# A macaron block on one Trainium2 core: h reaches the residual through the identity in the probabilities instead of through additions of its own

## The chip, the core and the metric

The kernel runs on one core of a Trainium2 chip. The core has a matrix engine (PE, TensorE), a vector engine (DVE, VectorE), an activation engine (ACT, ScalarE), a general engine (POOL, GpSimd) and a queue engine (SP, SyncE); each follows its own list of instructions, and they meet through semaphores. The metric is the time of one execution on the device, in microseconds, as the median of several runs.

## What is computed

The input x has 8 batches of 256 channels of 512 positions. The result is x after a feed-forward step, an attention step and a second feed-forward step, each behind a layer norm over the 512 positions:

```python
x = x + 0.5 * ffn(layernorm(x))          # gate, up, silu, down, with truncation to int8
h = layernorm(x)
q = transpose(h, (2, 0, 1))              # position, batch, channel
scores = einsum('lnc,lmc->lnm', q, q) / sqrt(256)
prob = softmax(scores, axis=-1)          # over the 8 batches, for each position
msg = einsum('lnm,lmc->lnc', prob, q)
x = x + (h + transpose(msg, (1, 2, 0)))
x = x + 0.5 * ffn(layernorm(x))
```

The change concerns the one `h +` in the last line but one: x gets h and the message.

## The kernel before

x stays on the chip as 16 tiles of 128 channels x 512 positions (`x_res`), four to a block, four blocks. The feed-forward pass runs block by block: gate and up matmuls for eleven slices of the inner dimension (line 463), silu and product (lines 624, 831), a rounding to integers that goes over ScalarE and VectorE in turn (signs at lines 631 and 658, "doubled" at 822, "ints" at 637 and 646), the down matmul (line 478), the same rounding again, and the addition of half the result to `x_res` (line 852). No scheduler is at work: the order on each engine is the order in which its part of the program is written, and semaphores hold it.

After a block of the first pass, its four tiles are normalised into `h_res` (statistics at 786 and 792 on VectorE, reciprocal deviation at 1080 and 1083 on GpSimd, normalisation at 797 on VectorE). For blocks 0 to 2 this happens in the middle of the next block; for the last block it follows at once, ahead of attention. `add_h` (line 276) then adds each tile of h to `x_res`: GpSimd does it for the blocks 0 to 2 (12 tiles, the last four of them around the last block's normalisation), VectorE for the last block (4 tiles, three ahead of the first masking, one ahead of the first division). The semaphore `h_added` counts the tiles, and VectorE waits for all 16 ahead of the first message addition.

Attention takes 8 steps of 64 positions. The 64 positions of all 8 batches are grouped (line 265: the first two steps partly by GpSimd, partly by VectorE, the later ones by GpSimd alone) into four groups of 128 columns, 16 positions x 8 batches each. For each step:

- PE: scores (line 523), a 128x128 matrix for each group; turning of the values (532); later turning of the probabilities (540) and the messages (550).
- VectorE: `mask_scores` (scale and mask at 952, so that a column meets only its own position; row maximum at 956), `softmax` (reciprocal of the sums at 962, product at 964), `add_messages` (line 973, PSUM to `x_res`), statistics of the new x (984).
- ScalarE: exponentials with their sums (707), copies of the turned values (716) and probabilities (723).

PE runs two steps ahead with the scores: the order in a step k is turned probabilities of k, turned values of k+1, scores of k+2, messages of k. VectorE's is the statistics of k-1, `softmax` of k+1, `mask_scores` of k+2, message addition of k. Around attention PE runs matmuls on the identity whose result nobody reads (`keep_clock`, line 511: 26 ahead of the first scores, 7 behind the last messages). `ident` is a 128x128 identity in float32 that PE uses for turning; GpSimd makes it at the start.

Of the kernel before, what the change touches and what calls it, by code (L numbers as in the profile page):

```python
# [17 lines left out]
ALU = mybir.AluOpType  # L18
# [11 lines left out]
P = 128  # L30
# [12 lines left out]
class Signals:  # L43


    def __init__(self, sem, program):
        self.turned_weight = sem(f"{program}_turned_weight")
        self.weight_ready = sem(f"{program}_weight_ready")
        self.half_ready = sem(f"{program}_half_ready")
        self.row_max = sem(f"{program}_row_max")  # L50
        self.scales_ready = sem(f"{program}_scales_ready")
        self.down_max = sem(f"{program}_down_max")
        self.down_max_all = sem(f"{program}_down_max_all")
        self.down_scale = sem(f"{program}_down_scale")
        self.ln_stats = sem(f"{program}_ln_stats")
        self.step_stats = sem(f"{program}_step_stats")
        self.ln_aggr = sem(f"{program}_ln_aggr")
        self.ln_eps = sem(f"{program}_ln_eps")
        self.ln_rstd = sem(f"{program}_ln_rstd")
        self.ln_done = sem(f"{program}_ln_done")  # L60
        self.turned_x = sem(f"{program}_turned_x")
        self.x_hi = sem(f"{program}_x_hi")
        self.x_lo = sem(f"{program}_x_lo")
        self.gate_ready = sem(f"{program}_gate_ready")
        self.up_ready = sem(f"{program}_up_ready")
        self.silu_done = sem(f"{program}_silu_done")
        self.inter_done = sem(f"{program}_inter_done")
        self.sign_done = sem(f"{program}_sign_done")
        self.doubled = sem(f"{program}_doubled")
        self.int_ready = sem(f"{program}_int_ready")  # L70
        self.q_ready = sem(f"{program}_q_ready")
        self.down_ready = sem(f"{program}_down_ready")
        self.down_copied = sem(f"{program}_down_copied")
        self.block_done = sem(f"{program}_block_done")
        self.h_stats = sem(f"{program}_h_stats")
        self.h_aggr = sem(f"{program}_h_aggr")
        self.h_eps = sem(f"{program}_h_eps")
        self.h_rstd = sem(f"{program}_h_rstd")
        self.h_done = sem(f"{program}_h_done")
        self.h_added = sem(f"{program}_h_added")  # L80
        self.grouped = sem(f"{program}_grouped")
        self.grouped_late = sem(f"{program}_grouped_late")
        self.scores_ready = sem(f"{program}_scores_ready")
        self.masked = sem(f"{program}_masked")
        self.neg_max = sem(f"{program}_neg_max")
        self.exp_done = sem(f"{program}_exp_done")
        self.sum_inv = sem(f"{program}_sum_inv")
        self.probs_ready = sem(f"{program}_probs_ready")
        self.turned_value = sem(f"{program}_turned_value")
        self.value_copied = sem(f"{program}_value_copied")  # L90
        self.turned_prob = sem(f"{program}_turned_prob")
        self.prob_copied = sem(f"{program}_prob_copied")
        self.msg_ready = sem(f"{program}_msg_ready")
        self.msg_added = sem(f"{program}_msg_added")
        self.sign_ready = sem(f"{program}_sign_ready")
        self.checked = sem(f"{program}_checked")
        self.worst_row = sem(f"{program}_worst_row")
        self.worst_all = sem(f"{program}_worst_all")
        self.verdict = sem(f"{program}_verdict")
        self.stored = sem(f"{program}_stored")  # L100
# [11 lines left out]
def macaron(nc, x, w_gate, w_up, w_down, out):  # L112
# [4 lines left out]
    NT = B * CC  # L117
    ST = 512 // P
    NB = NT // ST
# [3 lines left out]
    GR = 4  # L123
# [18 lines left out]
    with ExitStack() as ctx:  # L142
# [7 lines left out]
        x_res = sb("x_res", [P, NT, H], F32)  # L150
# [3 lines left out]
        h_res = stage[:, H0:SLOTS, :]  # L154
# [6 lines left out]
        ident = sb("ident", [P, P], F32)  # L161
# [24 lines left out]
        inv = sb("inv", [P, 2, GR], F32)  # L186
# [8 lines left out]
        probs = [attn(2 + b, 1).rearrange("p a (g k) -> p (a g) k", k=P) for b in range(2)]  # L195
# [72 lines left out]
        def steps_of_attention(eng, attend):  # L268
# [3 lines left out]
                attend(2 * k2 + 1, 1)  # L272
                attend(2 * k2 + 2, 0)
            attend(NK - 3, 1)

        def add_h(eng, s, j, sts):

            for st in sts:
                tile = bass.ds(ST * j + st, 1)
                eng.wait_ge(s.h_done, ST * j + st + 1)  # L280
                eng.tensor_tensor(x_res[:, tile, :], x_res[:, tile, :], h_res[:, tile, :],  # L281
                                  ALU.add).then_inc(s.h_added, 1)


        def read_verdict(m, eng):

# [469 lines left out]
        def vector_program(m, dve):  # L756
            s = m.s
# [201 lines left out]
            def softmax(k, b):  # L959

                dve.wait_ge(s.exp_done, k + 1)
                nc.vector.reciprocal(inv[:, b, :], sums[:, b, :]).then_inc(s.sum_inv, 1)
                dve.wait_ge(s.sum_inv, k + 1)
                nc.vector.tensor_tensor(probs[b][:, :, :], probs[b][:, :, :],
                                        inv[:, b, :].rearrange("p (g a) -> p g a", a=1).broadcast_to([P, GR, P]),
                                        ALU.mult).then_inc(s.probs_ready, 1)

            def add_message(k, c, batches):

# [23 lines left out]
            def attend(k, b):  # L993
                if isinstance(k, int) and k == NK - 3:
                    mask_scores(k + 2, b)
                    softmax(k + 1, 1 - b)
                    add_messages(k, slice(0, B))
                    return
                if not (isinstance(k, int) and k == 0):
                    step_stats(k - 1)  # L1000
                softmax(k + 1, 1 - b)
                mask_scores(k + 2, b)
                if isinstance(k, int) and k == 0:
                    dve.wait_ge(s.h_added, NT)
                add_messages(k, slice(0, B))

            def norm_after_attention():
# [40 lines left out]
            for k in range(2):  # L1048
                for c in range(CC):
                    group_positions(nc.vector, k, k, c, slice(EARLY, B)).then_inc(s.grouped_late, 1)  # L1050
            add_h(nc.vector, s, NB - 1, range(ST - 1))
            dve.wait_ge(mask_made, 2 * B)
            mask_scores(0, 0)
            add_h(nc.vector, s, NB - 1, [ST - 1])
            softmax(0, 0)
            mask_scores(1, 1)
            if m.ternary:
# [15 lines left out]
        def pool_program(m, pool):  # L1073
            s = m.s
# [50 lines left out]
            for j in range(1, NB - 1):  # L1125
                rstd_ln(j + 1)
                rstd_h(j - 1)
                add_h(nc.gpsimd, s, j - 1, range(ST))
                if m.ternary:
                    pool.wait_ge(s.checked, 1 + IT * j)  # L1130
                    clear_last_check_slot()
# [8 lines left out]
            if m.ternary:  # L1140
                pool.wait_ge(s.h_done, NT - ST)
                pool.wait_ge(s.checked, 1 + IT * (NB - 2) + 4)
                group_first_steps()
            add_h(nc.gpsimd, s, NB - 2, range(ST - 1))
            rstd_h(NB - 1)
            add_h(nc.gpsimd, s, NB - 2, [ST - 1])
            if not m.ternary:

                pool.wait_ge(s.h_done, NT)
# [91 lines left out]
```

## Time and profile before

| | before |
|---|---|
| median of 3 runs | 491.05 us (490.99 to 491.8) |
| the profiled execution, time | 491.1 us |
| the profiled execution, span of the trace | 489.4 us |
| PE busy | 472.1 us, 96% |
| ACT busy | 349.1 us, 71% |
| DVE busy | 309.1 us, 63% |
| POOL busy | 90.5 us, 18% |
| PE's share of the chain that ended last | 92% |
| granted TensorE clock, mean of the execution | 0.99 |

The shares are averages over stages with different limits. The first feed-forward pass fills the span up to about 221 us, attention the next 60 us, the second pass the rest. "Chain" is the chain of work that ended last, followed back from the last instruction of the execution: each piece is what the next piece waited for. "Granted clock" is the share of TensorE's full speed (2.4 GHz) that was granted in a stretch: 1.00 is 2.4 GHz, 0.50 is 1.2 GHz, a value between them is a mean over both.

### The profile page before, as it was taken

The page shows a single profiled execution, that of the slowest core. Times are in us where ns is not written, and L with a number is a line of the kernel's source. Part 1 is how long each engine was busy: PE and PEld are TensorE (multiplying, and loading weights), DVE is VectorE, ACT ScalarE, POOL GpSimd, SP SyncE. Part 2 cuts the span into 40 slices and gives each one's busy share as a digit, 9 for nine tenths or more (in the row PEclk, how much of TensorE's full clock was granted, in tenths as well). Part 3 has the DMA queues.
Part 4 walks back from the last instruction along what each step waited for, and adds up shares of the span by engine and source line. Part 5 has one row for each costly group of instructions (what it writes and reads, how often), then busy time and mean ns, then how long its engine had stood idle before and what let it go on. Part 6 is the DMA issues. An engine that isn't in the chain of part 4 may idle for free.

```text
span 489.4 us, 7674 instructions
## 1 busy us (share of the span) xinstructions
PE 472.1 (96%) x2422; PEld 296.3 (61%) x2422; DVE 309.1 (63%) x629; ACT 349.1 (71%) x640; POOL 90.5 (18%) x150
## 2 busy tenths in 40 slices
PE   7999999999999999996999899999999999999994
PEld 4666646565566565642999656656565566656551
DVE  5456658777777857669587964555555654554434
ACT  4888777888787878874466557686667676766665
POOL 4331801432152302055221101000100010000000
PEclk9999999999999999999899999999999999999998
DMA  8991421231032200000000000002000200020002
GB/s 292 356 329 61 152 80 45 64 85 41 22 83 67 59 1 0 1 1 1 1 0 1 1 2 0 1 0 87 1 2 0 86 1 0 0 87 0 0 2 90
DMA packets 22323, 25.73 MB, mean 53 GB/s; under 512 B 2448, under 2 KB 12688, under 8 KB 22288
## 3 DMA queue, kind: packets, MB, share of 16 engines
q1 hardware_dynamic: 22288, 25.30, 16.2%
q8 instruction: 17, 0.28, 0.2%
q14 instruction: 18, 0.15, 0.1%
HBM read 21.10 MB, written 4.19 MB: 52 GB/s over the span
## 4 chain that ended last, share of the span: by engine, by line
PE 92%; DVE 4%; ACT 2%; issue 1%; POOL 0%; ACTq 0%; POOLq 0%; DVEq 0%
PE bank L463 64%; PE bank L478 14%; PE bank L523 3%; PE bank L396 2%; PE bank L550 2%; PE bank L375 1%; PE bank L532 1%; PE bank L511 1%; DVE doubled L822 1%; DVE x_res L852 1%; PE bank L540 1%; ACT stage L707 1%; PE bank L417 1%; DVE h_st L786 0%; DVE stage L797 0%
## 5 line engine op out<-in xcount | busy, mean ns | idle before, releaser
L831 DVE SCALAR_TENSOR_TENSOR inter<-bank,up_scale,inter 128x512 f32<-128x512 f32 (+1 forms) x88 | 66.0, 750 | 100.6 <-PE bank L463 98.8
L822 DVE SCALAR_TENSOR_TENSOR doubled<-signs,inter 128x512 int16<-128x512 int8 (+1 forms) x120 | 84.8, 707 | 54.3 <-ACT signs L658 28.7
L463 PE MATMUL bank<-t_xhi,t_wup 128*128 128x512 f32 (+1 forms) x348 | 110.7, 439 | 0.0
L463 PE MATMUL bank<-t_xhi,t_wgate 128*128 128x512 f32 (+1 forms) x348 | 97.8, 402 | 0.0
L631 ACT ACTIVATE signs<-inter 128x512 int8<-128x512 f32 (+1 forms) x88 | 55.3, 629 | 52.6 <-DVE inter L831 51.9
L463 PE MATMUL bank<-t_xlo,t_hgate 128*128 128x512 f16 (+1 forms) x348 | 90.2, 382 | 0.0
L463 PE MATMUL bank<-t_xlo,t_hup 128*128 128x512 f16 (+1 forms) x348 | 89.4, 379 | 0.0
L637 ACT ACTIVATE ints<-doubled 128x512 int8<-128x512 int16 (+1 forms) x120 | 75.2, 627 | 16.9 <-DVE doubled L822 16.5
L478 PE MATMUL bank<-t_wdown,stage 128*128 128x512 bf16 (+1 forms) x352 | 77.6, 379 | 0.0
L463 PEld LDWEIGHTS bank<-t_xhi,t_wup 128*128 128x128 f32 (+1 forms) x348 | 64.9, 186 | 20.5
L624 ACT ACTIVATE inter<-bank,silu_scale 128x512 f32<-128x512 f32 (+1 forms) x88 | 60.0, 682 | 19.7 <-PE bank L463 16.8
L463 PEld LDWEIGHTS bank<-t_xhi,t_wgate 128*128 128x128 f32 (+1 forms) x348 | 63.7, 186 | 15.4
L463 PEld LDWEIGHTS bank<-t_xlo,t_hup 128*128 128x128 f16 (+1 forms) x348 | 34.2, 100 | 40.6 <-issue 1.6
L478 PEld LDWEIGHTS bank<-t_wdown,stage 128*128 128x128 bf16 (+1 forms) x352 | 34.0, 98 | 40.9 <-ACT stage L646 1.3
L646 ACT ACTIVATE stage<-ints 128x512 bf16<-128x512 int8 (+1 forms) x88 | 55.5, 631 | 2.9
L463 PEld LDWEIGHTS bank<-t_xlo,t_hgate 128*128 128x128 f16 (+1 forms) x348 | 28.5, 101 | 43.8 <-issue 21.5
L1080 POOL TENSOR_TENSOR ln_ve<-ln_mv,eps 128x1 f32<-128x1 f32 (+1 forms) x21 | 7.2, 341 | 174.8 <-DVE ln_mv L769 174.8
L656 ACT ACTIVATE inter<-bank,down_scale 128x512 f32<-128x512 f32 x32 | 21.9, 683 | 12.8 <-PE bank L478 12.7
L281 POOL TENSOR_TENSOR x_res<-x_res,stage 128x512 f32<-128x512 f32 x12 | 20.5, 1718 | 24.7 <-DVE stage L797 24.7
L852 DVE SCALAR_TENSOR_TENSOR x_res<-ints,x_res 128x512 f32<-128x512 int8 (+1 forms) x32 | 23.0, 721 | 2.3 <-ACT ints L637 2.0
L860 DVE SCALAR_TENSOR_TENSOR t_sign<-t_sign,scale_col,stage 128x512 int8<-128x512 int8 x33 | 24.2, 732 | 0.0
L804 DVE SCALAR_TENSOR_TENSOR t_xlo<-bank,t_xhi 128x512 f16<-128x512 f32 x32 | 20.4, 682 | 4.2 <-ACT t_xhi L614 4.2
(84 smaller groups left out, 455.6 us busy)
## 6 DMA issues: line engine op xcount, KB each, us to landing
stage<-in_L_ffn_w_gate_dram SPq DMA_DIRECT2D x20, 256.0 KB, 5.1
stage<-in_L_ffn_w_up_dram SPq DMA_DIRECT2D x20, 256.0 KB, 3.5
stage<-in_L_ffn_w_down_dram SPq DMA_DIRECT2D x20, 256.0 KB, 4.3
out_dram<-x_res SPq DMA_DIRECT2D x16, 256.0 KB, 2.1
x_res<-in_L_attn_x_dram SPq DMA_DIRECT2D x3, 1024.0 KB, 9.3
x_res<-in_L_attn_x_dram SPq DMA_DIRECT2D x4, 256.0 KB, 3.2
stage<-in_L_ffn_w_gate_dram SPq DMA_DIRECT2D x2, 192.0 KB, 5.1
stage<-in_L_ffn_w_up_dram SPq DMA_DIRECT2D x2, 192.0 KB, 4.9
```

The source lines that it names most:

```text
L281: eng.tensor_tensor(x_res[:, tile, :], x_res[:, tile, :], h_res[:, tile, :], ALU.add).then_inc(s.h_added, 1)
L463: last = nc.tensor.matmul(to[0:isz[i], 0, :], w[:, k, P * i:P * i + isz[i]], m.xt[part][:, k, :], start=(opens and k == 0), stop=(closes a ...
L478: product = nc.tensor.matmul(bank[DOWN_BANK + st][:, 0, :], m.q[0:isz[i], i, P * st:P * st + P], m.wd[0:isz[i], i, :], start=(i == 0), sto ...
L624: nc.scalar.activation(inter[0:n, i % 2, :], bank[GATE_BANK + i % 2][0:n, 0, :], ACT.Silu, scale=silu_scale[0:n, i:i + 1] if m.ternary els ...
L631: nc.scalar.activation(signs[0:isz[i], i % 2, :], inter[0:isz[i], i % 2, :], ACT.Sign).then_inc(s.sign_done, 1)
L637: nc.scalar.activation(ints[0:n, p, :], doubled[0:n, p, :], ACT.Copy, scale=0.499).then_inc(s.int_ready, 1)
L646: nc.scalar.activation(m.q[0:isz[i], i, :], ints[0:isz[i], i % 2, :], ACT.Copy).then_inc(s.q_ready, 1)
L656: nc.scalar.activation(inter[:, p, :], y, ACT.Identity, scale=down_scale[:, 0:1] if m.ternary else 2 * ACT_SCALE)
L822: nc.vector.scalar_tensor_tensor(doubled[0:n, p, :], signs[0:n, p, :], -0.5, inter[0:n, p, :], ALU.mult, ALU.add).then_inc(s.doubled, 1)
L831: nc.vector.scalar_tensor_tensor(inter[0:n, i % 2, :], bank[UP_BANK + i % 2][0:n, 0, :], up_scale[0:n, i:i + 1] if m.ternary else 2.0, int ...
L852: nc.vector.scalar_tensor_tensor(x_res[:, tile, :], ints[:, p:p + 1, :], 0.5, x_res[:, tile, :], ALU.mult, ALU.add).then_inc(s.block_done, 1)
L860: nc.vector.scalar_tensor_tensor(sign, sign, scale_col[:, bass.ds(slot, 1)], stage[:, CHECK0 + i, :], ALU.mult, ALU.not_equal, accum_out=v ...
```

## The change

The 16 additions of h to `x_res` go, with the function `add_h`, the semaphore `h_added` and VectorE's wait for it. In `softmax` the product of the exponentials with the reciprocal sums was one instruction over 128 x 512 elements, the reciprocals being read as a broadcast operand. It becomes four instructions, one for each group of 128 columns: the exponentials times the reciprocal sum of their row, read as one scalar per partition, plus `ident`. The matrix that PE then turns and multiplies with the values is probabilities plus identity, so that the message that is added to `x_res` holds h as well. The semaphore `probs_ready` is raised by the last of the four.

```diff
-        self.h_added = sem(f"{program}_h_added")
...
-        def add_h(eng, s, j, sts):
-
-            for st in sts:
-                tile = bass.ds(ST * j + st, 1)
-                eng.wait_ge(s.h_done, ST * j + st + 1)
-                eng.tensor_tensor(x_res[:, tile, :], x_res[:, tile, :], h_res[:, tile, :],
-                                  ALU.add).then_inc(s.h_added, 1)
-
...
                 dve.wait_ge(s.sum_inv, k + 1)
-                nc.vector.tensor_tensor(probs[b][:, :, :], probs[b][:, :, :],
-                                        inv[:, b, :].rearrange("p (g a) -> p g a", a=1).broadcast_to([P, GR, P]),
-                                        ALU.mult).then_inc(s.probs_ready, 1)
+                for g in range(GR):
+                    last = nc.vector.scalar_tensor_tensor(probs[b][:, g, :], probs[b][:, g, :], inv[:, b, g:g + 1],
+                                                          ident[:, :], ALU.mult, ALU.add)
+                last.then_inc(s.probs_ready, 1)
...
-                if isinstance(k, int) and k == 0:
-                    dve.wait_ge(s.h_added, NT)
                 add_messages(k, slice(0, B))
...
-            add_h(nc.vector, s, NB - 1, range(ST - 1))
             dve.wait_ge(mask_made, 2 * B)
             mask_scores(0, 0)
-            add_h(nc.vector, s, NB - 1, [ST - 1])
             softmax(0, 0)
             mask_scores(1, 1)
...
                 rstd_h(j - 1)
-                add_h(nc.gpsimd, s, j - 1, range(ST))
...
                 group_first_steps()
-            add_h(nc.gpsimd, s, NB - 2, range(ST - 1))
             rstd_h(NB - 1)
-            add_h(nc.gpsimd, s, NB - 2, [ST - 1])
```

VectorE's instructions between the last block's normalisation and the first two divisions, in the kernel before (`stage` holds h, the groups and the probabilities, `inv` the reciprocal sums):

```order
L797 TENSOR_SCALAR stage<-x_res,h_mv,h_rs 128x512 x4
L265 COPY stage<-stage 128x2x4x16 x4
L281 TENSOR_TENSOR x_res<-x_res,stage 128x512 x3
L952 SCALAR_TENSOR_TENSOR stage<-bank,mask 128x512
L956 TENSOR_REDUCE neg_max<-stage 128x4
L281 TENSOR_TENSOR x_res<-x_res,stage 128x512
L962 RECIPROCAL inv<-sums 128x4
L964 TENSOR_TENSOR stage<-stage,inv 128x512
```

The same place in the changed kernel, whose lines are numbered anew (952 is its reciprocal, 955 the division, 942 and 946 masking and maximum):

```order
L787 TENSOR_SCALAR stage<-x_res,h_mv,h_rs 128x512 x4
L264 COPY stage<-stage 128x2x4x16 x4
L942 SCALAR_TENSOR_TENSOR stage<-bank,mask 128x512
L946 TENSOR_REDUCE neg_max<-stage 128x4
L952 RECIPROCAL inv<-sums 128x4
L955 SCALAR_TENSOR_TENSOR stage<-stage,inv,ident 128x128 x4
```

The four additions (line 281) are gone, and the one product has become four instructions; all else stands in the same order.

GpSimd's instructions from the first groups to the loop that groups the later steps, in the kernel before (`h_ve` and `h_rs` belong to the last block's normalisation):

```order
L265 COPY stage<-stage 128x6x4x16 x4
L281 TENSOR_TENSOR x_res<-x_res,stage 128x512 x3
L1080 TENSOR_TENSOR h_ve<-h_mv,eps 128x2
L1083 TENSOR_TENSOR h_rs<-h_ve,minus_half 128x2
...
L281 TENSOR_TENSOR x_res<-x_res,stage 128x512
L1151 UNCONDITIONAL_BRANCH
```

And in the changed kernel:

```order
L264 COPY stage<-stage 128x6x4x16 x4
L1067 TENSOR_TENSOR h_ve<-h_mv,eps 128x2
L1070 TENSOR_TENSOR h_rs<-h_ve,minus_half 128x2
...
L1070 TENSOR_TENSOR h_rs<-h_ve,minus_half 128x1
L1135 UNCONDITIONAL_BRANCH
```

The three additions between the groups and the first reciprocal deviation are gone, and the one behind the last deviation as well.

## Rows read from the trace of the kernel before

**Rows 1.** The page's chain that ended last, share of the span by engine.

```profile
PE 92%; DVE 4%; ACT 2%; issue 1%; POOL 0%; ACTq 0%; POOLq 0%; DVEq 0%
```

**Rows 2.** The chain in order of time: start us, us, engine, line, count.

```profile
229.91 1.40 DVE stage L797
...
231.84 3.75 PE bank L523 x16
...
237.80 1.54 ACT stage L707 x8
...
239.58 0.70 DVE stage L964
...
240.33 0.66 PE bank L540 x4
...
240.98 1.79 PE bank L523 x16
```

**Rows 3.** PE in order of time: start us, us, operation [idle before].

```profile
221.52 5.78 PE L511 MATMUL bank<-ident_bf 128*128 128x512 bf16 x26
...
244.39 0.61 PE L540 MATMUL bank<-ident,stage 128*128 128x128 f32 x4
```

**Rows 4.** The same view, GpSimd.

```profile
112.19 2.32 POOL L281 TENSOR_TENSOR x_res<-x_res,stage 128x512 f32<-128x512 f32 x1 [1.46 <-DVE stage L797]
...
216.84 4.62 POOL L281 TENSOR_TENSOR x_res<-x_res,stage 128x512 f32<-128x512 f32 x3
...
229.76 1.26 POOL L281 TENSOR_TENSOR x_res<-x_res,stage 128x512 f32<-128x512 f32 x1
...
240.02 1.27 POOL L265 COPY stage<-stage 128x512 f32 x2 [1.29 <-PE bank L532]
```

**Rows 5.** The same view, VectorE, before attention.

```profile
217.59 2.74 DVE L822 SCALAR_TENSOR_TENSOR doubled<-signs,inter 128x512 int16<-128x512 int8 x2 [2.42 <-ACT signs L658]
...
220.25 2.36 DVE L852 SCALAR_TENSOR_TENSOR x_res<-ints,x_res 128x512 f32<-128x512 int8 x2
```

**Rows 6.** The same view, VectorE in the second block.

```profile
108.44 0.54 DVE L797 TENSOR_SCALAR stage<-x_res,h_mv,h_rs  x1
...
112.03 0.68 DVE L822 SCALAR_TENSOR_TENSOR doubled<-signs,inter 96x512 int16<-96x512 int8 x1
...
112.63 0.74 DVE L860 SCALAR_TENSOR_TENSOR t_sign<-t_sign,scale_col,stage 128x512 int8<-128x512 int8 x1
...
117.95 0.69 DVE L822 SCALAR_TENSOR_TENSOR doubled<-signs,inter 128x512 int16<-128x512 int8 x1 [0.89 <-ACT signs L658]
...
118.58 0.69 DVE L852 SCALAR_TENSOR_TENSOR x_res<-ints,x_res 128x512 int8 x1
```

**Rows 7.** Windows: busy us of each engine, granted TensorE clock (PEclk), DMA share, GB/s.

```profile
230.00:231.00 1.00, 0.00 (x0) 0.00 (x0) 1.00 (x1) 0.00 (x0) 1.00 (x1) 0.53 0.00 0
...
236.50:237.00 0.50, 0.50 (x4) 0.50 (x3) 0.50 (x1) 0.50 (x1) 0.00 (x0) 0.60 0.00 0
...
245.00:270.00 25.00, 25.00 (x227) 25.00 (x226) 20.50 (x49) 16.90 (x62) 5.24 (x10) 1.00 0.00 1
```

**Rows 8.** VectorE in order of time again, in attention.

```profile
243.31 0.18 DVE L962 RECIPROCAL inv<-sums 128x4 f32<-128x4 f32 x1 [1.62 <-ACT stage L707]
...
261.85 0.18 DVE L962 RECIPROCAL inv<-sums 128x4 f32<-128x4 f32 x1 [0.65 <-ACT stage L707]
...
273.52 0.69 DVE L973 TENSOR_TENSOR x_res<-x_res,bank 128x512 f32<-128x512 f32 x1 [0.45 <-PE bank L550]
```

**Rows 9.** The same view, ScalarE, the second sign of the last block.

```profile
217.94 0.61 ACT L658 ACTIVATE signs<-bank 128x512 int8<-128x512 f32 x1
```

**Rows 10.** VectorE's groups by form: busy us, mean ns, idle before, releaser.

```profile
L831 DVE SCALAR_TENSOR_TENSOR inter<-bank,up_scale,inter 128x512 f32<-128x512 f32 x80 | 60.1, 751 | 91.1 <-PE bank L463 89.3 <-PE bank L417 1.6
...
L952 DVE SCALAR_TENSOR_TENSOR stage<-bank,mask 128x512 f32<-128x512 f32 x8 | 5.5, 684 | 3.9 <-PE bank L523 3.9
...
L973 DVE TENSOR_TENSOR x_res<-x_res,bank 128x128 f32<-128x128 f32 x2 | 0.6, 275 | 0.0
```

## The prediction

> **What bounds the kernel now.** I read the chain of work that ended last first. PE holds 92% of it [rows 1]: the gate, up and down matmuls of the two feed-forward passes leave no gap that another engine could close. An addition that VectorE or GpSimd does beside those matmuls is free today, and its removal gives nothing. So only the attention stage between the two passes and its borders can answer to this change. There I read the chain piece by piece [rows 2], then each engine's instructions in order of time. Three places matter.
>
> *The border into attention.* PE ends its idle matmuls at 221.52 + 5.78 = 227.30 us [rows 3] and starts the first scores at 231.84 us [rows 2]. It waits for VectorE, which finishes the last block of the first feed-forward pass, normalises it into h and groups it. In that time GpSimd runs three of the additions that the change removes, from 216.84 to 221.46 us, and one more at 229.76 us [rows 4]. VectorE's instructions beside them are stretched: two doublings take 2.74 us and two additions of the down result 2.36 us [rows 5], where the same instructions take 0.69 us each in a block in which GpSimd is quiet [rows 6]. The last normalisation takes 1.40 us [rows 2] where 0.54 us is usual [rows 6].
>
> *The first scores.* They take 3.75 us, the third scores 1.79 us [rows 2]. The clock rows say why: the granted clock averages 0.53 in the microsecond from 230 us, that is full speed (2.4 GHz) for its first few hundredths and half speed (1.2 GHz) from about 230.1 us on, after PE had stood idle since 227.30 us. In the half microsecond from 236.5 us it averages 0.60 [rows 7]: it comes back at about 236.9 us.
>
> *The steady steps.* From 245 to 270 us PE is busy for all 25.00 us [rows 7]; VectorE has some 0.65 us to spare in a step (its idle time ahead of the reciprocal at 261.85 us [rows 8]).
>
> **The removed additions.** Sixteen additions of 128x512 go. Eight of GpSimd's twelve lie beside full PE stretches: worth nothing. VectorE's own four lie beside the first scores and beside ScalarE's exponentials: worth nothing by themselves. The wait for all of them ahead of the first message addition is long satisfied: nothing. GpSimd's last four are worth this:
> - Doublings and additions of the down result: (2.74 - 1.38) + (2.36 - 1.38) = 2.34 us of stretch. Not all comes back, since ScalarE hands over some inputs later than VectorE would then ask: the second sign ends at 217.94 + 0.61 = 218.55 us [rows 9], 0.27 us after an unstretched first doubling (217.59 + 0.69). I take off 0.45 us in all (that 0.27, and an estimated 0.2 for the second integers): 1.89 us.
> - The last normalisation: 1.40 - 0.54, 0.85 us.
>
> Sum 2.74 us. What is late next is VectorE itself; GpSimd's small instructions for the reciprocal deviations move with it, and PE's idle matmuls end at 227.30 us as before. The first scores then start at 231.84 - 2.74 = 229.1 us.
>
> **The clock.** The clock of the kernel before fell at 230.1 us. At 229.1 us it was still at 2.4 GHz, and PE would have been idle for 1.8 us then instead of the 2.8 us that went before the fall. I take it that the clock stays. From the first scores' start to the first transposition of probabilities the kernel before needs 240.33 - 231.84 = 8.49 us [rows 2], the exponentials beginning 237.80 - 231.84 = 5.96 us into it. At the full clock the scores take 1.79 us; about 0.3 us of hand-over, 0.68 us for the masking [rows 10] and as much for the maximum bring the exponentials to 3.55 us, and ScalarE's copies of the values that PE turns after the scores, half as many matmuls, end about then. That is 2.41 us earlier, and 6.08 us in place of 8.49 us.
>
> **The added cost.** One multiplication of 128x512, 0.70 us [rows 2], becomes four instructions of 128x128, each multiplying by a per-partition scalar and adding the identity. The trace has no such instruction. Bounds: the addition of 128x128 takes 275 ns [rows 10], and neighbours overlap by 0.08 us (a doubling of 0.68 us is followed after 0.60 us [rows 6]), so four would take 4 x 0.275 - 3 x 0.08 = 0.86 us, 0.16 us more than now. Upwards: the three-operand form with a scalar per partition takes 751 ns against 684 ns with a constant [rows 10]; with that 0.07 us each and no overlap at all, four take 1.40 us, 0.70 us more. I take the scalar's price and the overlap, 4 x 0.345 - 3 x 0.08 = 1.14 us, and with some 0.03 us for the seams d = 0.47 us per step: each part of it is a row's own difference. There are eight steps, and d shows at three places:
> - Step 0, before the first transposition: 0.47 us, wholly on the path. Gain there 2.41 - 0.47 = 1.94 us.
> - Step 1: the reciprocal starts at 243.31 us [rows 8], the multiplication 0.21 us later, so the probabilities are ready near 244.26 us; PE took them at 244.39 us [rows 3]. Of d, 0.13 us is hidden: loss 0.34 us.
> - Steps 2 to 5 are hidden under PE's work, as d is below the spare 0.65 us.
> - Steps 6 and 7 both lie on VectorE in the drain at the end, where VectorE is on the chain until the first transposition for the second pass. Its only spare time is 0.45 us ahead of the message addition at 273.52 us [rows 8]: loss 0.94 - 0.45 = 0.49 us.
>
> PE's work is unchanged: the messages' matmuls have the same shapes, and the message additions the same operands. GpSimd's copies that group the next steps meet VectorE's four instructions in the first steps only; the first rival deals with that.
>
> **The sum.** 2.74 + 1.94 - 0.34 - 0.49 = 3.85 us. The profiled execution took 491.1 us with a span of 489.4 us; the median of the runs is 491.05 us, so the two are on one footing and 491.05 - 3.85 = 487.2 us. With d at 0.16 us: 2.74 + 2.25 - 0.03 - 0 = 4.96 us, 486.1 us. With d at 0.70 us: 2.74 + 1.71 - 0.57 - 0.95 - 0.20 (four steps that no longer hide it) = 2.73 us, 488.3 us.
>
> **Rivals.**
> *GpSimd gets in between the four instructions.* At the full clock two scores and two turnings of values take PE about 3 x 1.79 = 5.4 us from the first scores' start; GpSimd then copies two groups, 1.27 us for both [rows 4]; VectorE's four instructions run from 5.33 us on. If each copy slips in between two of them, the first probabilities come up to 1.2 us later: gain 2.65 us, 488.4 us. For it: the doubling at 217.59 us had to wait for a GpSimd addition, and the next addition for the doubling. Against: two VectorE instructions in a row, from 112.03 and 112.63 us [rows 6], kept a GpSimd addition waiting from 112.19 us through both (2.32 us instead of 1.26 us [rows 4]). Four in a row should hold it off as well. The Trainium skill, SBUF — State Buffer, "Who interferes with whom", says that a VectorE instruction with two SBUF inputs and a GpSimd instruction that reads SBUF exclude each other, and that whoever issues first keeps the other out for the whole instruction; by that rule alone, four short instructions offer three more openings than one long one, which would be this rival. The trace agrees with the exclusion (the 2.74 us), and at 112.19 us not with an opening at each seam. Chance 0.11.
>
> *The clock falls all the same.* If the first transposition then comes 8.49 us after the first scores plus d, as at half speed now, 2.74 - 0.47 - 0.34 - 0.49 = 1.44 us are left, 489.6 us; if it falls in the middle of the first scores, about half of the 2.41 us is kept, 488.4 us. I put this case at 489.0 us. For it: the fall followed 2.8 us of idle time, and 1.8 us is not far below; nor did the clock come back for 5 us once PE worked again. Against: it was at full speed at 229.1 us. Chance 0.15.
>
> *The stretch is not GpSimd's.* If the doublings were late for ScalarE's sake, only the 0.85 us is gained, the scores start at 231.0 us, after the clock's fall, and 0.85 - 0.47 - 0.34 - 0.49 = -0.45 us: 491.5 us, which is no change. Against: the instructions themselves are longer, not the idle time ahead of them. Chance 0.05.
>
> *Slower: small VectorE instructions cost more than the rows allow.* The place is the division by the sums in all eight steps. Every term in d grows at once, and above the spare 0.65 us the four middle steps too: the gain is 2.74 + 2.41 - d - (d - 0.13) - (2d - 0.45) - 4(d - 0.65) and is used up at d = 1.04 us, that is with the four instructions 0.42 us apart. At 0.45 us apart (d = 1.18 us) the loss is 1.1 us: 492.2 us. Against: VectorE's 128-element row stands at 275 ns [rows 10]. Chance 0.05.
>
> **How the numbers follow.** The forecast has 0.64: 487.2 us, by itself 486.0 to 488.3 us. The range goes on through the first rival and most of the second, to 489.3 us, and down to 485.9 us. A measurement of this kernel can tell about 0.2%, 1.0 us, from no change. Faster by more: forecast and the first two rivals, 0.64 + 0.11 + 0.15, less a hundredth for the last's edge: 0.89. Within: 0.06, slower: 0.05.
>
> **What would show it.** In the changed kernel's trace: the doublings and additions after 217.6 us at 0.69 us each; the first scores near 229.1 us and 1.8 us long, with a granted clock of 1.00 throughout; four instructions within 1.1 to 1.2 us in each step; steady steps without a wait of PE; PE's only new waits in steps 1, 6 and 7, below 0.5 us each. The prediction is wrong if the scores still start after 230.5 us, if the clock falls, or if the reciprocal no longer waits for ScalarE in the middle steps.

## The result, and the profile after

| | before | after |
|---|---|---|
| median | 491.07 us (20 runs, 489.92 to 492.78) | 489.98 us (20 runs, 487.91 to 491.43) |
| ratio | | 0.9973, 95% interval 0.9964 to 0.9981 |
| the profiled execution, time | 491.1 us | 489.85 us |
| the profiled execution, span | 489.4 us | 488.1 us |
| DVE busy | 309.1 us | 307.5 us |
| POOL busy | 90.5 us | 70.4 us |

The change makes the kernel faster by 0.27%, 1.1 us in the medians. The sign is as forecast; 3.85 us were predicted, and 489.98 us lies above the range of 485.9 to 489.3 us.

The median stands for two kinds of executions. In thirteen of the twenty the mean granted clock is 0.992 to 0.995, and they took 489.80 to 491.43 us (median 490.18 us); in the other seven it is 0.997 or 0.998, and they took 487.91 to 489.28 us (median 488.73 us). The profiled execution is one of the thirteen (0.992). The fall of its clock in attention, shown below, takes 0.0035 off the mean by itself (it loses 1.70 of 488.1 us), and a second one from 483.3 us on, after PE's last matmul, takes 0.005 more. So I read the seven as executions that kept the clock through attention; this is an inference from the means, as none of the seven was profiled.

In the changed kernel line 812 is the doubling, 842 the addition of the down result, 787 the normalisation into h, 952 the reciprocal, 955 the division with the identity, 513 the scores, 522 and 530 the turning of values and probabilities, 540 the messages, 264 the groups, 501 the idle matmuls, 386 the turning of x. VectorE at the border, in order of time (start us, us, operation, idle before it):

```profile
218.03 0.69 DVE L812 SCALAR_TENSOR_TENSOR doubled<-signs,inter 128x512 int16<-128x512 int8 x1 [2.42 <-ACT signs L648]
219.09 0.69 DVE L812 SCALAR_TENSOR_TENSOR doubled<-signs,inter 128x512 int16<-128x512 int8 x1 [0.37 <-ACT signs L648]
219.70 1.47 DVE L842 SCALAR_TENSOR_TENSOR x_res<-ints,x_res 128x512 f32<-128x512 int8 x2
...
227.10 2.05 DVE L787 TENSOR_SCALAR stage<-x_res,h_mv,h_rs 128x512 f32<-128x512 f32 x4
```

The doublings take 0.69 us each and the two additions 1.47 us, where [rows 5] has 2.74 and 2.36 us; the four normalisations end within 2.05 us. PE from there on:

```profile
221.95 5.78 PE L501 MATMUL bank<-ident_bf 128*128 128x512 bf16 x26
229.69 2.72 PE L513 MATMUL bank<-stage 128*128 128x128 f32 x16 [1.97 <-DVE stage L264]
232.21 1.92 PE L522 MATMUL bank<-ident,stage 128*128 128x128 f32 x8
233.92 2.11 PE L513 MATMUL bank<-stage 128*128 128x128 f32 x16
235.86 1.04 PE L522 MATMUL bank<-ident,stage 128*128 128x128 f32 x8
238.08 0.65 PE L530 MATMUL bank<-ident,stage 128*128 128x128 f32 x4 [1.18 <-DVE stage L955]
...
242.55 0.65 PE L530 MATMUL bank<-ident,stage 128*128 128x128 f32 x4 [0.24 <-DVE stage L955]
...
276.77 2.25 PE L386 MATMUL bank<-ident,xn 128*128 128x128 f32 x16 [0.93 <-DVE xn L771]
```

PE stands idle for 1.97 us ahead of the first scores, 4.54 us before [rows 2, 3]: 2.57 us are gained at the border, the 2.74 us of the prediction but for a sixth of a microsecond. But the first scores take 2.72 us, not 1.8 us, and the first transposition (line 530) comes 238.08 - 229.69 = 8.39 us after their start, where the prediction had 6.55 us and the kernel before needed 8.49 us. The windows of the granted clock (third figure from the end of a line):

```profile
229.00:230.00 1.00, 0.30 (x3) 0.34 (x4) 0.79 (x5) 0.00 (x0) 0.00 (x0) 1.00 0.00 0
230.00:231.00 1.00, 1.00 (x11) 1.00 (x10) 0.00 (x0) 0.00 (x0) 0.00 (x0) 0.92 0.00 0
231.00:232.00 1.00, 1.00 (x7) 1.00 (x7) 0.00 (x0) 0.00 (x0) 0.00 (x0) 0.50 0.00 0
234.00:235.00 1.00, 1.00 (x10) 1.00 (x10) 0.00 (x0) 0.84 (x3) 0.68 (x2) 0.88 0.00 0
```

The clock falls 0.8 of the way through the microsecond from 230 us, after PE has worked again for 1.2 us, and comes back in the one from 234 us. The second disturbance stands in VectorE's division of step 0 and GpSimd's copies of groups:

```profile
236.32 0.18 DVE L952 RECIPROCAL inv<-sums 128x4 f32<-128x4 f32 x1 [2.39 <-ACT stage L697]
236.54 1.49 DVE L955 SCALAR_TENSOR_TENSOR stage<-stage,inv,ident 128x128 f32<-128x128 f32 x4
```

```profile
234.32 1.17 POOL L264 COPY stage<-stage 128x512 f32 x2 [5.76 <-PE bank L522]
237.09 1.41 POOL L264 COPY stage<-stage 128x512 f32 x2 [1.60 <-PE bank L522]
```

The four divisions take 1.49 us here and 1.14 us in all later steps; the fourth alone lasts from 237.33 us for 0.70 us, beside a copy that began at 237.09 us.

So in this execution the sum is: border 2.57 us; from scores to transposition 0.10 us; step 1 a loss of (242.55 - 238.08) - (244.39 - 240.33) = 0.41 us; from there to the turning of x at 276.77 us a loss of 0.57 us, the kernel before taking 278.04 - 244.39 = 33.65 us and this one 276.77 - 242.55 = 34.22 us. That is 1.7 us; the spans differ by 1.3 us, since PE came to its idle matmuls 0.43 us later in this execution (221.95 against 221.52 us).

### The profile page after: what moved, and what is told of

It reads as the page before. It is cut to its first block, busy times and chain, and to the rows that moved or that the text cites. A ratio compares the mean times of both kernels' runs of the same rounds, so it can differ in the third digit from the quotient of the medians.

```text
span 488.1 us, 7673 instructions
## 1 busy us (share of the span) xinstructions
PE 470.7 (96%) x2414; PEld 294.9 (60%) x2422; DVE 307.5 (63%) x649; ACT 348.9 (71%) x640; POOL 70.4 (14%) x138
## 4 chain that ended last, share of the span: by engine, by line
PE 89%; DVE 5%; ACT 2%; issue 1%; DMA 1%; POOL 1%; SPq 0%; ACTq 0%; DVEq 0%; POOLq 0%
PE bank L453 63%; PE bank L468 14%; PE bank L513 2%; PE bank L386 2%; PE bank L540 2%; PE bank L365 1%; PE bank L522 1%; DMA stage<-in_L_ffn_w_up_dram 1%; PE bank L530 1%; DVE stage L955 1%; ACT stage L697 1%; DVE doubled L812 1%; PE bank L407 1%; DVE h_st L776 1%; DVE x_res L842 1%
## 5 line engine op out<-in xcount | busy, mean ns | idle before, releaser
L812 DVE SCALAR_TENSOR_TENSOR doubled<-signs,inter 128x512 int16<-128x512 int8 (+1 forms) x120 | 83.2, 693 | 54.7 <-ACT signs L648 29.2
L468 PE MATMUL bank<-t_wdown,stage 128*128 128x512 bf16 (+1 forms) x344 | 75.8, 379 | 0.5
L842 DVE SCALAR_TENSOR_TENSOR x_res<-ints,x_res 128x512 f32<-128x512 int8 (+1 forms) x32 | 22.0, 689 | 2.4 <-ACT ints L627 2.0
L752 DVE BATCH_NORM_STATS2 ln_st<-x_res 128x6 f32 (+1 forms) x28 | 18.9, 674 | 4.1 <-DMA x_res<-in_L_attn_x_dram 4.1
```

Of the source, the lines that this page charges most:

```text
L468: product = nc.tensor.matmul(bank[DOWN_BANK + st][:, 0, :], m.q[0:isz[i], i, P * st:P * st + P], m.wd[0:isz[i], i, :], start=(i == 0), sto ...
L812: nc.vector.scalar_tensor_tensor(doubled[0:n, p, :], signs[0:n, p, :], -0.5, inter[0:n, p, :], ALU.mult, ALU.add).then_inc(s.doubled, 1)
L842: nc.vector.scalar_tensor_tensor(x_res[:, tile, :], ints[:, p:p + 1, :], 0.5, x_res[:, tile, :], ALU.mult, ALU.add).then_inc(s.block_done, 1)
```

## The experiments

The theory behind the first experiments: two things kept the gain of 1.94 us between first scores and first transposition away, the fall of the clock and GpSimd's copies, which got in between the short divisions. Each comparison has the kernel before on the same chip (medians 491.19, 491.24 and 491.19 us in the three groups of runs). In the fences below lines are again numbered anew in kernels with edits of their own.

### The parts apart: the removal, the division, GpSimd's last four additions

The removal alone:

```diff
-                for g in range(GR):
-                    last = nc.vector.scalar_tensor_tensor(probs[b][:, g, :], probs[b][:, g, :], inv[:, b, g:g + 1],
-                                                          ident[:, :], ALU.mult, ALU.add)
-                last.then_inc(s.probs_ready, 1)
+                nc.vector.tensor_tensor(probs[b][:, :, :], probs[b][:, :, :],
+                                        inv[:, b, :].rearrange("p (g a) -> p g a", a=1).broadcast_to([P, GR, P]),
+                                        ALU.mult).then_inc(s.probs_ready, 1)
```

> The changed kernel with the old single division and no identity: the additions of h are removed and nothing stands in their place (h is left out of the residual). It gives what the removal is worth without the added cost. Theory (removal 2.6 us at the border; the four divisions cost 0.8 us in step 0, 0.4 us in step 1, 0.5 us in the drain): 1.2 to 1.7 us below the changed kernel, 488.3 to 488.8 us. Rival (the four divisions are hidden and cost nothing): 490.0 us.

Measured: 488.05 us, ratio 0.9933 (0.9919 to 0.9948), 3.1 us below the kernel before and lower than expected. PE in it:

```profile
229.47 2.90 PE L513 MATMUL bank<-stage 128*128 128x128 f32 x16 [1.97 <-DVE stage L264]
...
237.18 0.66 PE L530 MATMUL bank<-ident,stage 128*128 128x128 f32 x4 [0.50 <-DVE stage L954]
```

The clock fell during the first scores here too (2.90 us), in a kernel that has no added division; the first transposition comes 7.71 us after them. The division alone, in the kernel before:

```diff
-                nc.vector.tensor_tensor(probs[b][:, :, :], probs[b][:, :, :],
-                                        inv[:, b, :].rearrange("p (g a) -> p g a", a=1).broadcast_to([P, GR, P]),
-                                        ALU.mult).then_inc(s.probs_ready, 1)
+                for g in range(GR):
+                    last = nc.vector.scalar_tensor_tensor(probs[b][:, g, :], probs[b][:, g, :], inv[:, b, g:g + 1],
+                                                          ident[:, :], ALU.mult, ALU.add)
+                last.then_inc(s.probs_ready, 1)
```

> The kernel before with the four divisions that add the identity, and the additions kept (h enters the residual twice). It gives the added cost alone. Theory: d = 0.45 us in step 0, 0.35 us in step 1 and 0.5 us in the drain, 1.3 us in all: 492.4 us. Rival A (the copies of GpSimd get in between in step 0): 0.3 to 0.6 us more. Rival B (the cost is hidden): 491.1 us.

Measured: 493.32 us, ratio 1.0045 (1.0028 to 1.0062), 2.1 us above the kernel before. The direction is rival A's, the size is more: rival A had 0.3 to 0.6 us above 492.4 us, and it is 0.9 us. In the profile 1.06 us of it lie between first scores and first transposition, 0.42 us in step 1 and 0.57 us behind it. The division of step 0 in VectorE's list, and GpSimd's copies beside it:

```profile
239.34 1.84 DVE L965 SCALAR_TENSOR_TENSOR stage<-stage,inv,ident 128x128 f32<-128x128 f32 x4
```

```profile
239.79 1.26 POOL L265 COPY stage<-stage 128x512 f32 x2 [1.20 <-PE bank L532]
```

1.84 us instead of 1.14: 0.70 us go to GpSimd. And GpSimd's last four additions alone, put back into the changed kernel (the function, the semaphore and VectorE's wait for it, which come back with them, are left out of the cut):

```diff
...
                 group_first_steps()
+            add_h(nc.gpsimd, s, NB - 2, range(ST - 1))
             rstd_h(NB - 1)
+            add_h(nc.gpsimd, s, NB - 2, [ST - 1])
```

> The changed kernel with GpSimd's last four additions put back where they were (the third block's tiles then get h twice); VectorE's four and the eight early ones stay away, the division adds the identity. It undoes that one part. Theory (the gain at the border is GpSimd's absence there): the two doublings take 2.7 us again, the last normalisation 1.4 us, the first scores start 2.6 us later, and the whole comes out like the kernel before with the added division (493.3 us): 492.7 to 493.5 us. Rival (the gain comes from VectorE's own additions or from elsewhere): 490 to 490.5 us.

Measured: 493.56 us, ratio 1.0048 (1.0034 to 1.0062), the theory's number to within 0.1 us. VectorE and PE in it:

```profile
217.94 2.74 DVE L821 SCALAR_TENSOR_TENSOR doubled<-signs,inter 128x512 int16<-128x512 int8 x2 [2.42 <-ACT signs L657]
220.60 2.35 DVE L851 SCALAR_TENSOR_TENSOR x_res<-ints,x_res 128x512 f32<-128x512 int8 x2
...
228.76 2.88 DVE L796 TENSOR_SCALAR stage<-x_res,h_mv,h_rs 128x512 f32<-128x512 f32 x4
```

```profile
232.18 3.75 PE L522 MATMUL bank<-stage 128*128 128x128 f32 x16 [4.54 <-DVE stage L265]
```

The stretched 2.74 and 2.35 us are back, and PE waits 4.54 us again. The border's 2.57 us belong to these four additions; the twelve others, with the division in place, are worth nothing that shows. The removal is worth some 3.1 us, and the division, 2.1 us by itself, takes most of that back.

### The clock

```diff
-            keep_clock(26)
+            keep_clock(34)
```

> The changed kernel with 34 instead of 26 idle matmuls ahead of the first scores, so that PE stands idle for about 0.2 us instead of 1.97 us there. Theory (the missing gain went with the clock, which fell at 230.9 us, 1.2 us into the first scores): the granted clock is 1.00 from 220 to 285 us in every execution, the first scores take 1.8 us instead of 2.72 us, and the time falls by 1.0 to 2.0 us against the changed kernel, to 488.0 to 489.0 us. Rival A (GpSimd's copies get in between the four divisions): with the clock kept the four take 1.7 to 2.3 us in step 0 instead of 1.14 us, and the gain over the changed kernel is only 0.5 to 1.2 us. Rival B (the clock has nothing to do with it): 490.0 us, as the changed kernel.

Measured: 489.53 us, ratio 0.996 (0.9945 to 0.9976): half a microsecond below the first measurement of the changed kernel, whose 0.9973 lies within this interval. Neither theory came as it stood: in the profile the clock stayed through the first scores and fell later, and the division took 1.91 us, as rival A had it, but for a gain just under rival A's 0.5 us.

```profile
221.79 7.50 PE L501 MATMUL bank<-ident_bf 128*128 128x512 bf16 x34
229.53 2.02 PE L513 MATMUL bank<-stage 128*128 128x128 f32 x16 [0.24 <-DVE stage L264]
...
236.97 0.66 PE L530 MATMUL bank<-ident,stage 128*128 128x128 f32 x4 [1.88 <-DVE stage L955]
237.47 3.40 PE L513 MATMUL bank<-stage 128*128 128x128 f32 x16
```

```profile
229.00:237.00 8.00, 5.87 (x51) 5.38 (x49) 4.18 (x12) 2.73 (x10) 2.40 (x4) 1.00 0.00 0
237.00:238.00 1.00, 1.00 (x8) 1.00 (x9) 0.97 (x2) 0.33 (x1) 0.00 (x0) 0.85 0.00 0
238.00:239.00 1.00, 1.00 (x7) 1.00 (x7) 0.34 (x2) 0.99 (x5) 0.00 (x0) 0.50 0.07 16
```

The first scores take 2.02 us. The division, at 1.91 us, now makes PE wait 1.88 us, and behind that wait the clock falls: the scores of step 2 take 3.40 us. What the first gap no longer costs, the second does. Four of the six executions have a mean clock of 0.992 and took 489.49 to 490.17 us; the two with a higher one, 0.995 and 0.998, took 488.76 and 488.69 us. The kernel before with the same kind of edit:

```diff
-            keep_clock(26)
+            keep_clock(45)
```

> The kernel before with 45 instead of 26 idle matmuls ahead of the first scores, so that PE stands idle for some 0.4 us instead of 4.5 us. Theory: the clock stays at 1.00, the first transposition comes 6.1 to 6.5 us after the first scores instead of 8.49 us, and the time falls by 2.0 to 2.4 us to 488.7 to 489.1 us, with no other edit. Rival (the clock falls without harm, since the scores wait for other engines as well): less than 0.5 us.

Measured: 489.13 us, ratio 0.9954 (0.9939 to 0.9969): 2.1 us faster, with the additions and the old division kept. From first scores to first transposition:

```profile
232.16 2.02 PE L523 MATMUL bank<-stage 128*128 128x128 f32 x16 [0.46 <-DVE stage L265]
...
238.37 0.66 PE L540 MATMUL bank<-ident,stage 128*128 128x128 f32 x4 [0.66 <-DVE stage L964]
```

6.21 us instead of 8.49 us. In the kernel before, the clock is worth 2.28 us, where the prediction had 2.41 us. Six more idle matmuls in the second gap, with the copies where they are:

```diff
-        def keep_clock(count):
+        def keep_clock(count, idle=IDLE_BANK):
...
-                    nc.tensor.matmul(quarters(IDLE_BANK), ident_bf16[:, :],
+                    nc.tensor.matmul(quarters(idle), ident_bf16[:, :],
...
-            keep_clock(26)
+            keep_clock(34)
...
             turn_values(1, 1)
+            keep_clock(6, 7)
```

> The changed kernel with 34 idle matmuls ahead of the first scores and 6 more, on a bank that attention leaves free, between the second turning of values and the first transposition of probabilities. GpSimd's copies stay where they are. Theory: the division of step 0 still takes 1.9 us, but PE's wait for it is filled, the clock stays at 1.00, the scores of step 2 take 1.8 us instead of 3.40 us: 1.0 to 1.6 us below the kernel with 34 alone (489.5 us), 487.9 to 488.5 us. Rival (the fall there is hidden, the division's stretch is what counts): 489.3 us or more.

Measured: 488.80 us, ratio 0.9951 (0.9934 to 0.9968), 0.7 us below the kernel with 34 alone, which ran in another group. VectorE and PE in it:

```profile
235.29 1.91 DVE L956 SCALAR_TENSOR_TENSOR stage<-stage,inv,ident 128x128 f32<-128x128 f32 x4
```

```profile
235.22 1.46 PE L501 MATMUL bank<-ident_bf 128*128 128x512 bf16 x6
237.26 0.66 PE L530 MATMUL bank<-ident,stage 128*128 128x128 f32 x4 [0.59 <-DVE stage L956]
237.75 1.95 PE L513 MATMUL bank<-stage 128*128 128x128 f32 x16
```

The division is as long as before, 1.91 us, but PE's scores of step 2 take 1.95 us. The direction is the theory's; the gain is less than the 1.0 us that it set as the least.

### GpSimd between the four divisions

```diff
-            keep_clock(26)
+            keep_clock(34)
...
                 group_step(2 * k2, 0)
+                pool.wait_ge(s.probs_ready, 2 * k2 - 1)
                 group_step(2 * k2 + 1, 1)
```

> The changed kernel with 34 idle matmuls ahead of the first scores, and GpSimd's copies for step 3 (and later odd steps) wait until the division of step 0 (of two steps before) is done. Theory (with the first gap closed, the division of step 0 stretched from 1.14 to 1.91 us by GpSimd's copies made PE wait 1.88 us ahead of the first transposition, and the clock fell there instead): the four take 1.14 us, PE waits about 1.1 us, the clock stays at 1.00 in most executions, and the time is 487.4 to 488.2 us. Rival (PE's wait of 1.1 us still lets the clock fall, or the copies then come too late for the scores of step 3): 488.7 us or more.

Measured: 488.02 us, ratio 0.9934 (0.9919 to 0.9949), as the theory had it.

```profile
235.58 1.14 DVE L955 SCALAR_TENSOR_TENSOR stage<-stage,inv,ident 128x128 f32<-128x128 f32 x4
```

```profile
230.12 2.02 PE L513 MATMUL bank<-stage 128*128 128x128 f32 x16 [0.23 <-DVE stage L264]
...
236.78 0.66 PE L530 MATMUL bank<-ident,stage 128*128 128x128 f32 x4 [1.11 <-DVE stage L955]
237.27 1.95 PE L513 MATMUL bank<-stage 128*128 128x128 f32 x16
...
241.25 0.65 PE L530 MATMUL bank<-ident,stage 128*128 128x128 f32 x4 [0.24 <-DVE stage L955]
```

The division is 1.14 us, PE waits 1.11 us, the clock stays (granted 1.00 from 220 to 245 us), and the transposition comes 6.66 us after the first scores; the prediction had 6.55 us. Against the kernel with the second gap filled, in the same group of runs, its median is 0.78 us lower, though the intervals overlap; the stretch of the division that it is rid of is 1.91 - 1.14 = 0.77 us. The wait alone:

```diff
+                pool.wait_ge(s.probs_ready, 2 * k2 - 1)
```

> The changed kernel with the copies' wait alone, 26 idle matmuls as before. Theory: the four divisions of step 0 take 1.14 us instead of 1.49 us in executions in which the clock falls during the first scores, which is worth 0.35 us, and somewhat more where it does not: 489.2 to 489.7 us. Rival (the copies' place is of no account): 490.0 us.

Measured: 488.78 us, ratio 0.9942 (0.9924 to 0.996), lower than expected. In the profiled execution the clock fell during the first scores, and the transposition came 8.15 us after them:

```profile
229.06 3.17 PE L513 MATMUL bank<-stage 128*128 128x128 f32 x16 [1.96 <-DVE stage L264]
...
237.21 0.66 PE L530 MATMUL bank<-ident,stage 128*128 128x128 f32 x4 [0.95 <-DVE stage L955]
```

So this fall does not need a stretched division: the four take 1.14 us in this profile. Its median is 0.76 us above that of the kernel that has both edits, but the intervals overlap, and the clock's falls do not seem to explain it: the three executions with a mean clock of 0.998 took 487.79 to 488.89 us, the three with 0.995, among them the profiled one, 487.30 to 489.27 us. Where the 0.76 us come from stays open. How much the wait gains over the changed kernel is not settled by these runs, as the next one shows. The changed kernel itself, once more:

> The changed kernel once more, unaltered, beside the two others: 489.5 to 490.2 us. In its profile either the clock falls during the first scores and the first division takes up to 1.5 us, or the clock stays until PE waits for that division, which then takes 1.9 us and PE waits near 1.9 us.

Measured: 488.96 us, ratio 0.9948 (0.9933 to 0.9963), a microsecond below its first measurement and below the 489.5 us expected. Three of the five executions have a mean clock of 0.998 and took 488.16 to 489.12 us; the profiled one has 0.992 and, at 490.09 us, is the longest. In it the clock falls at the other place:

```profile
229.68 2.02 PE L513 MATMUL bank<-stage 128*128 128x128 f32 x16 [1.97 <-DVE stage L264]
...
237.12 0.66 PE L530 MATMUL bank<-ident,stage 128*128 128x128 f32 x4 [1.89 <-DVE stage L955]
237.62 3.06 PE L513 MATMUL bank<-stage 128*128 128x128 f32 x16
```

```profile
235.16 1.91 DVE L955 SCALAR_TENSOR_TENSOR stage<-stage,inv,ident 128x128 f32<-128x128 f32 x4
```

```profile
238.00:239.00 1.00, 1.00 (x9) 1.00 (x8) 0.48 (x2) 0.99 (x4) 0.00 (x0) 0.62 0.00 0
```

The clock stays through the first scores (2.02 us), the division takes 1.91 us, PE waits 1.89 us, and the clock falls behind that wait (3.06 us for the scores of step 2). Both profiled executions of one and the same kernel lose the clock once, at one of two places. By the mean clocks most executions of the first measurement lose it and most of this one do not, which is the likely reason for the microsecond between the two medians.

### Better than both

```diff
-            keep_clock(26)
+            keep_clock(34)
...
             add_h(nc.vector, s, NB - 1, [ST - 1])
+            add_h(nc.vector, s, NB - 2, range(2))
             softmax(0, 0)
             mask_scores(1, 1)
+            add_h(nc.vector, s, NB - 2, range(2, ST))
...
-            add_h(nc.gpsimd, s, NB - 2, range(ST - 1))
             rstd_h(NB - 1)
-            add_h(nc.gpsimd, s, NB - 2, [ST - 1])
```

> The kernel before, with the additions kept and the old single division, but GpSimd's last four additions given to VectorE, two into its wait for the first exponentials and two into its wait for the second, and 34 idle matmuls. Theory (the gain lies in clearing GpSimd from the border, not in doing without the additions; they are free where VectorE waits): first scores at 2.6 us less, clock kept, no added division: 486.2 to 486.9 us. Rival (the additions in VectorE's waits collide with GpSimd's copies or come late for the first messages): 487.5 us or more.

Measured: 487.58 us, ratio 0.9924 (0.9904 to 0.9944), the rival's number: the three additions behind the first masking ran into GpSimd's copies and took 2.41 us. Spread out, with the copies' wait (the edit is against the kernel just above):

```diff
...
             add_h(nc.vector, s, NB - 1, [ST - 1])
-            add_h(nc.vector, s, NB - 2, range(2))
+            add_h(nc.vector, s, NB - 2, [0])
             softmax(0, 0)
             mask_scores(1, 1)
-            add_h(nc.vector, s, NB - 2, range(2, ST))
+            add_h(nc.vector, s, NB - 2, [1, 2])
...
                 if isinstance(k, int) and k == 0:
+                    add_h(nc.vector, s, NB - 2, [3])
                     dve.wait_ge(s.h_added, NT)
...
+                pool.wait_ge(s.probs_ready, 2 * k2 - 1)
                 group_step(2 * k2 + 1, 1)
```

> The kernel before with the additions kept and the old division, GpSimd's last four additions given to VectorE one by one: one behind the first masking, two behind the second, one ahead of the first message addition; 34 idle matmuls; GpSimd's copies for odd steps wait for the division two steps before. Theory (in the kernel with two additions behind the first masking they ran into GpSimd's copies and held up the first division, 0.92 us long, and PE waited 1.41 us): PE waits 0.6 to 0.9 us ahead of the first transposition, and the time is 486.6 to 487.3 us. Rival (the additions are no longer the bound there): 487.6 us.

Measured: 486.50 us, ratio 0.991 (0.9892 to 0.9927), 4.7 us below the kernel before, 3.5 us below the changed one in its first measurement and 2.5 us below it in the same group of runs; 0.1 us lower than expected. Which of the two edits, the spreading or the wait, brought how much of it was not separated.

```profile
221.72 7.50 PE L511 MATMUL bank<-ident_bf 128*128 128x512 bf16 x34
229.46 2.02 PE L523 MATMUL bank<-stage 128*128 128x128 f32 x16 [0.24 <-DVE stage L265]
...
235.68 0.66 PE L540 MATMUL bank<-ident,stage 128*128 128x128 f32 x4 [0.66 <-DVE stage L964]
...
239.74 0.61 PE L540 MATMUL bank<-ident,stage 128*128 128x128 f32 x4
```

The transposition comes 6.22 us after the first scores, and the step behind it takes 4.06 us, as in the kernel before: no division with an identity is on the path.

## Why the prediction was wrong, step by step

- *What bounds the kernel, and where the change can act.* Held. The eight early additions and VectorE's own four are free: with GpSimd's last four back, nothing of the gain is left.
- *The border, 2.74 us.* Measured 2.57 us, and shown to be GpSimd's last four additions by putting them back. The rival in which the stretch was not GpSimd's falls.
- *d = 0.47 us.* Four divisions take 1.14 us against 0.69 us: 0.45 us. The bounds of 0.16 and 0.70 us were far too wide (the upper one is 0.68 us by its own terms, 4 x 0.345 - 0.70); the scalar's price and the overlap of the rows were right. The rival with 0.42 us for each instruction falls.
- *Step 1, 0.34 us, and the drain, 0.49 us.* Measured 0.41 and 0.57 us.
- *The first scores at the full clock, 3.55 us to the exponentials.* The terms named add up to 3.45 us, not 3.55 us. In the profile with 34 idle matmuls and the copies' wait, the exponentials begin 3.57 us after the first scores, so the figure held where the clock did.
- *"Four in a row should hold it off as well."* This step failed. GpSimd's copies got in between the divisions, for 0.35 us in the first profile and 0.70 to 0.77 us in five others. The one row at 112.19 us, where a GpSimd addition waited through two long instructions, was taken for a rule. Holding the copies back until the division is done leaves the four divisions at 1.14 us in both kernels that do so. By the Trainium skill, SBUF — State Buffer, "Who interferes with whom", the port pair that VectorE and GpSimd share is an exclusive lock, and the order of issue decides who blocks; the traces agree, as the stretch comes and goes with the copies. The rival had this mechanism and a price of up to 1.2 us, but a chance of 0.11, and it left out what can follow: PE's wait for the division grows to as much as 1.89 us, and the clock falls behind it.
- *"I take it that the clock stays."* This step failed too. In the first profile the clock fell 1.2 us into the first scores, although PE had been idle for 1.97 us instead of 4.54 us; in the second it stayed there and fell behind the wait for the division. The fall at the second place hangs on the step above: with 34 idle matmuls and the division at 1.14 us, PE's wait is 1.11 us, and the clock stayed in that profile; it stayed as well where idle matmuls left 0.59 us of the wait. The fall at the first place does not: it came in the profiles with the copies held back and with the old division too (first scores of 3.17 and 2.90 us). If the seven executions of the first measurement with the higher mean clock are those that kept it, a fall costs 490.18 - 488.73 = 1.45 us in the changed kernel, and thirteen of twenty executions paid it. With both repaired the kernel takes 488.02 us, a gain of 3.2 us where 3.85 us were predicted; of the difference the border, step 0, step 1 and the drain explain 0.17 + 0.11 + 0.07 + 0.08 = 0.43 us, and the remaining 0.2 us is within the spread of the runs.

The range missed since the rivals were priced one at a time. The clock's rival reached to 489.6 us and GpSimd's to 488.4 us, but the changed kernel had both, or one and its consequence, in both of its profiled executions.

## What to carry to other kernels

Where GpSimd shares a stretch with VectorE, count the seams: an instruction cut into four short ones offers a waiting GpSimd copy three more openings; here one copy in between cost 0.35 us on the path, and two cost 0.70 to 0.77 us. Where a gain rests on TensorE's clock, ask not only whether the old gap is short enough but which wait comes next once PE is faster; here the gain of the first gap was spent at the second. One profile then shows one case: the mean clock of every execution says how often it happens. And before work is taken away from a crowded border at a price, ask whether another engine can do it in its waits: here the additions are free there, the identity is not.

## What the runs showed that was not expected

- One kernel, two profiled executions: PE was idle for 1.97 us ahead of the first scores in both, and the clock fell 1.2 us after PE had begun again in one, and not there in the other.
- A GpSimd addition waited through two VectorE instructions in a row in the kernel before (2.32 us, [rows 4]), while a copy got in at two seams in a row between the short divisions (1.91 us instead of 1.14 us). What makes the difference was not tried.
- The changed kernel's medians in two groups of runs, 489.98 and 488.96 us, differ by a microsecond, as much as the change itself is worth; its runs spread over 3.5 us. Parted by mean granted clock, the twenty runs of the first group make two sets that do not overlap.
